# Counting the pairs of nodes in the edge loops of the message-passing layers instead of in the mixture of experts

**Profile.** One profiled execution on the slowest core, in us unless ns is written; L12 is line 12 of the kernel. 1 busy time (PEld: TensorE's weight loads), 2 busy tenths in 40 slices (PEclk: granted clock), 3 DMA queues, 4 the chain that ended last, 5 costly groups with the idle time before them and its releaser, 6 DMA issues. The chain is left out here.

```text
span 3572.1 us, 37227 instructions
## 1 busy us (share of the span) xinstructions
PE 3061.1 (86%) x8201; PEld 1257.1 (35%) x8201; DVE 2338.1 (65%) x3978; ACT 1255.9 (35%) x3844; POOL 1397.5 (39%) x1533
## 2 busy tenths in 40 slices
PE   3988888888887888887888888999999999978978
PEld 1333343222242222242222233444454444434434
DVE  7888855888846888837888835455417888982031
ACT  4666625444435444435444332222220001001010
POOL 5777724777715777706777600111110000020000
PEclk9999999999999999999999999899989999989955
DMA  6777725777726777717777601100000000000000
GB/s 203 211 210 210 210 78 172 211 210 211 210 59 208 211 210 210 211 38 221 210 211 211 193 3 39 27 15 15 15 24 13 12 24 12 12 27 0 0 30 4
DMA packets 153154, 411.03 MB, mean 115 GB/s; under 512 B 38006, under 2 KB 46657, under 8 KB 152902
## 3 DMA queue, kind: packets, MB, share of 16 engines
q0 software_dynamic: 109632, 358.78, 34.7%
q1 hardware_dynamic: 41977, 47.43, 4.4%
q10 hardware_dynamic: 1338, 2.62, 0.2%
HBM read 390.56 MB, written 13.54 MB: 113 GB/s over the span
## 5 line engine op out<-in xcount | busy, mean ns | idle before, releaser
L899 PE MATMUL sum_ps<-gathered_rows,one_hot_dst 128*128 128x512 f32 x2736 | 1423.7, 627 | 256.2 <-DVE gathered_rows L703 188.5
L675 POOL DMA_INDIRECT gathered_rows<-node_table,src_i x1368 | 1293.6, 946 | 709.5 <-issue 299.0
L703 DVE SCALAR_TENSOR_TENSOR gathered_rows<-we_ps,weight_neg,gathered_rows 128x512 f32<-128x512 f32 x1368 | 1013.5, 748 | 337.5 <-DMA gathered_rows<-node_table,src_i 326.0
L899 PEld LDWEIGHTS sum_ps<-gathered_rows,one_hot_dst 128*128 128x128 f32 x2736 | 435.7, 190 | 1110.1 <-issue 720.0
L832 ACT ACTIVATE one_hot_dst<-dst_distance 128x128 f32<-128x128 f32 x1368 | 422.5, 309 | 788.5 <-PE sum_ps L899 781.4
L824 ACT ACTIVATE dst_distance<-iota_dst,dst_neg 128x128 f32<-128x128 f32 x1368 | 527.8, 386 | 0.0
L715 DVE TENSOR_TENSOR agg<-sum_ps,agg 125x512 f32 x684 | 466.3, 682 | 16.0 <-PEq L902 14.5
L1610 PE MATMUL pair_ps<-pair_hot_src,pair_hot_dst 128*128 128x417 bf16 x1152 | 222.1, 341 | 14.8 <-DVE pair_counts L1708 14.3
L1769 POOL TENSOR_TENSOR edges_of_source<-pair_counts 125x1251 f32<-125x1251 f32 x1 | 2.8, 2823 | 574.5 <-POOLq L1547 574.5
L1699 DVE TENSOR_SCALAR pair_hot_src<-iota_src,src_f 128x1251 bf16<-128x1251 int16 x388 | 213.3, 550 | 0.0
L1666 ACT ACTIVATE x_normed<-mmm_ps,moe_b_now 128x500 f32<-128x500 f32 (+1 forms) x48 | 29.2, 609 | 448.7 <-PE mmm_ps L1592 448.7
(11 more groups left out here) (307 smaller groups left out, 2483.6 us busy)
## 6 DMA issues: line engine op xcount, KB each, us to landing
gathered_rows<-node_table,src_i POOLq DMA_INDIRECT x1368, 3.7
node_table<-xe SPq DMA_DIRECT2D x40, 256.0 KB, 2.0
gine_w<-in_L_gnn_W SPq DMA_DIRECT2D x8, 1024.0 KB, 13.9
moe_w<-in_L_ffn_W SPq DMA_DIRECT2D x16, 512.0 KB, 4.7
q_and_peak<-qT SPq DMA_DIRECT2D x8, 312.5 KB, 3.3
k_and_one<-kT SPq DMA_DIRECT2D x8, 312.5 KB, 4.4
out_x<-x_nodes SPq DMA_DIRECT2D x1, 1562.5 KB
x_nodes<-in_x ACTq DMA_DIRECT2D x1, 1280.0 KB, 9.7
```

The costliest lines, as they stand in the source:

```text
L675: gp.indirect_dma_start(out=rowsb[:, s, :], out_offset=None, in_=k.node_table[:, :], in_offset=bass.IndirectOffsetOnAxis(ap=k.src_i[:, t:t ...
L703: vec.scalar_tensor_tensor(rowsb[:, s, :], we_ps[:], k.weight_neg[:, t:t + 1], rowsb[:, s, :], ALU.mult, ALU.max).then_inc(mixed, 1)
L899: pe.matmul(sum_ps[g % BANKS][:], hot[:, s, :], rowsb[:, s, :], start=(j == 0), stop=(j == TG - 1)).then_inc(slot_free, 1)
```

**Timings so far.**

| what | value |
| --- | --- |
| time, median of 3 runs | 3564.92 us (3563.48 to 3572.76) |
| the profiled execution: its own time, its span | 3573.79 us, 3572.1 us |
| busy over the span: TensorE, VectorE, ScalarE, GpSimd | 3061.1, 2338.1, 1255.9, 1397.5 us |
| granted TensorE clock, mean (1.0 is full speed) | 0.943 |
| edge loop of the second layer, from 700 to 980 us: DMA share, rate | 0.74, 211 GB/s |
| the pair matmuls in the mixture, first to last start | 2688.1 to 3192.2 us |
| ScalarE's GELU in the mixture, 128 x 500 from PSUM (one in three is 128 x 250) | 609 ns mean |

**Reference program.**

```python
# N = 1250 nodes, D = 512, E = 41250 edges (src, dst)
edge_index = jnp.stack([src, dst])
x = x + gnn0(layernorm(x), edge_index, edge_weight1)      # 4 layers:
    # m = relu(x[src] + edge_attr @ We + be); agg = segment_sum(m, dst)
    # h = ((1 + eps) * x + agg) @ W1 + b1; h = relu(batchnorm(h)); x = relu(h @ W2 + b2)
x = x + ffn0(layernorm(x))     # causal attention, 8 heads; then a mixture of 8 experts, all of them used:
    # out = sum_e gate[:, e] * (gelu(y @ W1[e] + b1[e]) @ W2[e] + b2[e])
x = x + gnn1(layernorm(x), edge_index)
    # sums = segment_sum((x @ wn)[dst], src); counts = segment_sum(1, src)
    # x @ wc + sums / counts + bias
x = x + ffn1(layernorm(x))     # a small network on a few columns
```

**Modification.** The pairs are no longer counted in the mixture. They are counted in the edge loops of the last three layers, 30 groups of four tiles in each (90 in all), spread evenly: the loop has 171 groups of two edge tiles, and in four of each 5.7 of them one pair tile is done beside the edge tiles. For the sources ScalarE makes a row of signs, sign(2 i + 1 - 2 src), in bf16, one instruction of 1251 columns; VectorE makes the destination one-hot, times 0.5; TensorE multiplies them in three parts of 417 columns into three PSUM banks that the dense part uses otherwise. The product is half of a signed sum; VectorE copies its last column (half the number of edges of each destination in the group) and adds it and the product to a table of unsigned 16-bit integers, which so holds the running count of edges with a source up to i. The table is zeroed in the first layer's dense part, written to DRAM after the last loop, read back at the start of the mixture, and turned into counts there by ten subtractions of each column from the next. To make room, the gathered rows have 11 buffers instead of 12, `uT` shares the memory of `xe`, and the signs and pair one-hots lie in `hT`, which the edge loop does not use.

```diff
 def gine_layers(k):
-    SLOTS = 12
+    SLOTS = 11
+    STEPS = 3
+    PAIR_AT = [i * NG // GPL for i in range(GPL)]      # GPL = 30, NG = 171
+    FIRST_PAIRS = L - PAIR_LAYERS                      # 4 - 3
-        uT = k.sbuf("uT", [P, KC, N], F32, c)
+        uT = k.xe[:].rearrange("p b n -> p (b n)")[:, 0:KC * N].rearrange("p (c n) -> p c n", c=KC)
+        sums_of_pairs = k.sbuf("sums_of_pairs", [P, NB, NW], U16, c)
...
+                sp.wait_ge(pairs_added, NPG)
+                sp.dma_start(k.pair_sums, sums_of_pairs[:].rearrange("p b n -> p (b n)")).then_inc(pairs_sent, 16)
+                sp.wait_ge(pairs_sent, 16)
...
+                gp.iota(iota_s[:], [[2, NW]], base=1, channel_multiplier=0).then_inc(iota_set, 1)
...
+                def pair_block_at(p):
+                    return vec.value_load(k.block_n[0:1, p:p + 1], min_val=0, max_val=(NB - 1) * NW)
+
+                def pair_tile(u):                       # VectorE
+                    if u >= 4:
+                        vec.wait_ge(pair_multiplied, u - 3)
+                    vec.tensor_scalar(pair_hot[:, u % 4, :], k.iota_dst[:], k.pair_dst[:, u:u + 1], 0.5,
+                                      ALU.is_equal, ALU.mult).then_inc(pair_hot_set, 1)
+
+                def add_pairs(p, at):
+                    vec.wait_ge(pair_multiplied, TPG * (p + 1))
+                    vec.tensor_copy(pair_deg[:], pair_ps[:, 2, NWC - 1:NWC]).then_inc(pair_deg_set, 1)
+                    vec.wait_ge(pair_deg_set, p + 1)
+                    into = sums_of_pairs[0:NP].rearrange("p b n -> p (b n)")[:, ds(at, NW)].rearrange(
+                        "p (c n) -> p c n", c=3)
+                    vec.scalar_tensor_tensor(into, pair_ps, pair_deg[:, 0:1], into, ALU.add, ALU.add
+                                             ).then_inc(pairs_added, 1)
...
                     for g in range(NG + LAG):
                         if g < NG:
+                            if l >= FIRST_PAIRS:
+                                for i, g0 in enumerate(PAIR_AT):
+                                    if 0 <= g - g0 < TPG:
+                                        pair_tile(((l - FIRST_PAIRS) * GPL + i) * TPG + g - g0)
                             for t in range(g * TG, (g + 1) * TG):
                                 tile(l, t)
                         if g >= LAG:
                             add(l, g - LAG, at)
                             if g - LAG + 1 < NG:
                                 at = block_at(g - LAG + 1)
+                            if l >= FIRST_PAIRS:
+                                p = (l - FIRST_PAIRS) * GPL
+                                if g - LAG - 4 in PAIR_AT:
+                                    add_pairs(p + PAIR_AT.index(g - LAG - 4), pair_at)
+                                if g - LAG - 3 in PAIR_AT:
+                                    pair_at = pair_block_at(p + PAIR_AT.index(g - LAG - 3))
...
+                def pair_tile(u):                       # ScalarE, called before the one-hot of every second tile
+                    if u >= STEPS:
+                        act.wait_ge(pair_multiplied, u - STEPS + 1)
+                    act.activation(step[:, u % STEPS, :], iota_s[:], ACT.Sign, bias=k.pair_src_neg[:, u:u + 1]
+                                   ).then_inc(pair_ready, 1)
...
+                def count_pairs(u):                     # TensorE, called after sums(l, g)
+                    p, j = divmod(u, TPG)
+                    if j == 0:
+                        pe.wait_ge(pairs_added, p)
+                    pe.wait_ge(pair_ready, u + 1)
+                    pe.wait_ge(pair_hot_set, u + 1)
+                    for n in range(3):
+                        mm = pe.matmul(mm_ps[1 + n][:, 0:NWC], pair_hot[:, u % 4, :],
+                                       step[:, u % STEPS, n * NWC:(n + 1) * NWC], start=(j == 0), stop=(j == TPG - 1))
+                    mm.then_inc(pair_multiplied, 1)
...
+                        pe.wait_ge(added2, l * NB)      # ahead of each loop but the first
...
+                            pe.wait_ge(pairs_added, (l - FIRST_PAIRS + 1) * GPL)      # behind it
...
 def mixture(k):
...
+                sp.dma_start(pair_sums[:].rearrange("p b n -> p (b n)"), k.pair_sums).then_inc(pairs_loaded, 16)
...
-                            if GROUP_OF[n] is not None:
-                                count_pairs(e, GROUP_OF[n])
...
+                vec.wait_ge(pairs_loaded, 16)
+                for b in range(NB):
+                    vec.tensor_copy(k.pairs[:, b, 0:1], pair_sums[0:NP, b, 0:1]).then_inc(pairs_set, 1)
+                    vec.tensor_tensor(k.pairs[:, b, 1:NW], pair_sums[0:NP, b, 1:NW], pair_sums[0:NP, b, 0:NW - 1],
+                                      ALU.subtract).then_inc(pairs_set, 1)
                 with vec.Fori(0, EXPERTS // 2) as q:
                     for h in range(2):
                         e = 2 * q + h
                         for n, (kind, b) in enumerate(ITEMS):
-                            g = GROUP_OF[n]
-                            if g is not None:
-                                pair_hots(e * GPE + g + 1, (g + 1) % 2)
...
-                            if g is not None:
-                                add_pairs(e * GPE + g)
...
-                gp.memset(k.pairs[:], 0.0).then_inc(cleared, 1)
```

More of the change, by code:

```diff
@@ L9 @@
 I16 = mybir.dt.int16
+U16 = mybir.dt.uint16
 ALU = mybir.AluOpType
@@ L33 @@
 EXPERTS = 8
-GPE = -(-NPG // EXPERTS)
-NGW = GPE * EXPERTS + 1
-TW = NGW * TPG
+PAIR_LAYERS = 3
+GPL = NPG // PAIR_LAYERS
+assert GPL * PAIR_LAYERS == NPG
+TW = NPG * TPG
 FAR = 1.0e4
@@ L273, in _ @@
                 ch.step(gp.iota(k.block_n[0:1, T0 // TPG:NPG], [[NW, NB - 1]], base=NW, channel_multiplier=0))
-                ch.step(gp.memset(k.block_n[0:1, NPG:NGW], 0))
                 ch.step(gp.memset(one_of[:], 1.0))
@@ L379, in _ @@
                 for i, (out, scale) in enumerate(((k.src_i[:, 0:T0], 1.0), (k.dst_neg[:, 0:T0], -1.0),
-                                                  (k.dst_rel[:, 0:T0], 1.0), (k.weight_neg[:, 0:T0], -1.0),
-                                                  (k.src_f[:, 0:T0], 1.0))):
+                                                  (k.pair_dst[:, 0:T0], 1.0), (k.weight_neg[:, 0:T0], -1.0),
+                                                  (k.pair_src_neg[:, 0:T0], -2.0))):
                     act.wait_ge(tiles_turned, i + 1)
@@ L391, in _ @@
                                              (k.weight_neg[:, T0:T], 2 * a0, a0, -1.0),
-                                             (k.src_f[:, T0:T0 + a1], 3 * a0, a1, 1.0),
-                                             (k.dst_rel[:, T0:T0 + a1], 3 * a0 + a1, a1, 1.0)):
+                                             (k.pair_src_neg[:, T0:T0 + a1], 3 * a0, a1, -2.0),
+                                             (k.pair_dst[:, T0:T0 + a1], 3 * a0 + a1, a1, 1.0)):
                     act.activation(out, fix_ps[:, at:at + wide], ACT.Copy, scale=scale).then_inc(fix_out, 1)
@@ L555, in _ @@
                 ch.mark(vec.memset(k.weight_neg[:, T:T + 1], 0.0))
-                ch.mark(vec.memset(k.src_f[:, NPG * TPG:TW], 0.0))
-                ch.mark(vec.memset(k.dst_rel[:, NPG * TPG:TW], -1.0))
                 ch.wait()
@@ L563, in gine_layers @@
     nc, a = k.nc, k.a
-    SLOTS = 12
+    SLOTS = 11
     LAG = 2
+    NWC = NW // 3
+    STEPS = 3
+    PAIR_AT = [i * NG // GPL for i in range(GPL)]
+    FIRST_PAIRS = L - PAIR_LAYERS
     USES = [len(range(s, T, SLOTS)) for s in range(SLOTS)]
@@ L571, in gine_layers @@
         agg = k.sbuf("agg", [NP, NB, D], F32, c)
-        uT = k.sbuf("uT", [P, KC, N], F32, c)
         hT = k.sbuf("hT", [P, KC, N], F32, c)
+        uT = k.xe[:].rearrange("p b n -> p (b n)")[:, 0:KC * N].rearrange("p (c n) -> p c n", c=KC)
+        sums_of_pairs = k.sbuf("sums_of_pairs", [P, NB, NW], U16, c)
+        iota_s = k.sbuf("iota_src_odd", [P, NW], I16, c)
+        pair_deg = k.sbuf("pair_half_degree", [NP, 1], F32, c)
+        spare = hT[:].rearrange("p c n -> p (c n)")
+        step = spare[:, 0:STEPS * 640].bitcast(BF16).rearrange("p (s n) -> p s n", s=STEPS)[:, :, 0:NW]
+        pair_hot = spare[:, STEPS * 640:STEPS * 640 + 4 * 64].bitcast(BF16).rearrange("p (s n) -> p s n", s=4)
         xe, table_sent = k.xe, k.table_sent
@@ L596, in gine_layers @@
         sum_ps = [k.psum(f"sum_ps{i}", [P, BANK], F32, c) for i in range(BANKS)]
-        mm_ps = [k.psum(f"mm_ps{i}", [P, BANK], F32, c) for i in range(4)]
+        mm_all = k.psum("mm_ps", [P, 4 * BANK], F32, c)
+        mm_ps = [mm_all[:, i * BANK:(i + 1) * BANK] for i in range(4)]
+        pair_ps = mm_all[0:NP, BANK:4 * BANK].rearrange("p (c n) -> p c n", c=3)[:, :, 0:NWC]
         we_ps = k.psum("we_ps", [P, BANK], F32, c)
@@ L628, in gine_layers @@
         layer_over = S("layer_over")
+        iota_set, sums_cleared, pair_hot_set, pair_ready = S("pair_iota_set"), S("pair_sums_cleared"), S("pair_hot_set"), S("pair_ready")
```

(46 more changed lines are left out.)

**Effect.** Change in run time: -4.2%.

The changed kernel takes 3416.81 us (median, 3413.88 to 3418.09) against 3567.22 us for the kernel before: ratio 0.9576, 95% interval [0.9559, 0.9593]. It is faster by 150 us, and the time lies 8 us under the predicted range.

What follows compares the result with a forecast made beforehand. The prediction took TensorE to bound the mixture and VectorE, instead of GpSimd's gathers, the changed edge loops. It summed 3565 - 215 + 150 = 3500 us and forecast 3495 us, between 3425 and 3570.

Steps and rivals of the forecast that it cites:

- the predicted range: The whole kernel's time after the change: between 3425 and 3570 us, faster with chance 0.82.
- The gain in the mixture: Mixture, bound by TensorE: pair matmuls and the idle time before them go, taking about 215 us off the end.
- The loss in the loops: Last three edge loops: VectorE's added pair work makes it the bound, costing 50 us per layer, 150 us over three.
- So VectorE becomes the bound: Edge loops: VectorE's 12.4 us plus 3.0 to 3.4 us of new work per pair group exceeds the gathers' 14.2 us.
- TensorE takes the pair matmuls into its gaps: Edge loops: the cheap bf16 pair matmuls fit into TensorE's idle time; no cost was added for them.
- ScalarE just below the pace: Edge loops: ScalarE with its four sign steps needs 12.8 us per pair group, under the gathers' 14.2 us.
- The way to the other side: Edge loops: TensorE's waits, ScalarE's steps and VectorE's load add up to 17 us per 5.7 groups; kernel near 3600 us.
- the prediction's sum of 3500 us: Whole kernel: 3565 us before, less 215 us in the mixture, plus 150 us in the loops.

**Why the prediction failed in its size, though not in its direction.**

**The main cause.** Counting the pairs in the mixture cost 222 us there, TensorE's own time, and 7 us in the stages behind it; counting them in the edge loops costs 62 us there, and 11 us in the first dense part. That is the gain: 156 us between the two profiled executions, 150 us between the medians (3567.2 and 3416.8 us). With no count at all the kernel before took 3335 us, with its experts at 285 us instead of 507, as in the changed kernel. The 62 us in the loops are TensorE's: without its wait for its own matmuls at the end of each group of edge tiles the three loops took 426 to 429 us instead of 445 to 446 (425 in the kernel before), and the changed kernel 3360.8 us.

**The gain in the mixture: right.** The forecast was 215 us, from 222.1 us of pair matmuls and 14.8 us of idle time before them. Measured were 222.0 us, and 7.4 us more after the experts. About half of the 7.4 us come right behind the experts' last matmul, where VectorE before had its last pair one-hots and additions to finish (it began the layer norm 5.9 us after that matmul's start, and now after 2.1 us); the rest lies in two stages where the granted clock was a little higher (1.00 instead of 0.98, and 0.51 instead of 0.50), and was not followed up.

**The loss in the loops: wrong in size and in its engine.** The step that failed is "So VectorE becomes the bound, at 15.4 to 16.2 us instead of 14.2: by estimate 50 us per layer, 150 us over three". The loops lost 21 us per layer, 62 us in all. The step added up the durations of VectorE's instructions: 748 ns a tile, 681 ns an addition of a sum, 285 ns a one-hot. In the timeline these follow each other after 0.66, 0.60 and 0.20 us, because each begins about 0.08 us before the one ahead has ended. The kernel before showed it too: in its second loop, from 700 to 980 us, 224 tiles of 749 ns and 113 additions of 681 ns add up to 244.7 us, and VectorE was busy for 227.6 us. So VectorE's work for 5.7 groups is 13.5 us, not 15.4, and less than the 14.2 us that the gathers need. That the loops lost time all the same was luck for the forecast: with VectorE's work at 13.5 us its own reasoning gives no loss at all, and 3565 - 215 = 3350 us. With the pair one-hots taken away from VectorE, 0.8 us of those 13.5, the loops stayed at 444 to 445 us. The Trainium skill, on the page "VectorE: DVE Perf Modes", says in the section "The DRAIN you can't avoid" that the next operation does not start until the pipe is empty, but that one that is not held starts earlier, and gives the conditions in the section "Two Vector instructions with no wait between them"; the trace shows the early start, by the 0.08 us.

**The bound that was missed is TensorE.** The prediction said that TensorE takes the pair matmuls into its gaps, and put them at nothing; this step failed too. The gaps were small: in the kernel before a group of two edge tiles took TensorE at least 2.25 us of the gathers' 2.49, because at the end of each group it waited for its own matmuls before it told VectorE, which left it idle for 0.30 us. A group with a pair tile takes 2.71 us, so the 5.7 groups over which four pair tiles are spread, with the remaining waits, take 14.85 us, 21 us more per layer. Without that wait, with VectorE waiting for the matmuls' own semaphore, the changed kernel took 3360.8 us instead of 3416.8, and its loops 426 to 429 us instead of 445 to 446. The same edit in the kernel before did not shorten these loops (3566.7 us, loops 424 to 426 us): there the gathers set the pace and the wait lay in TensorE's slack. The Trainium skill, page "TensorE: Matmul & The Clock Gate", section "Step-by-step: what each phase is for", says that the drain of one matmul overlaps the fill of the next in a stream; the trace agrees in so far as the wait that breaks the stream costs 0.46 us a group, of which 0.30 us are idle time; how much of it is that drain no run here shows.

**ScalarE just below the pace: right.** The prediction put ScalarE at 12.8 us of the gathers' 14.2. A row of signs took 1.33 us (1.2 was the estimate), and with the signs left out the loops stayed at 444 to 446 us. In the changed kernel ScalarE stood waiting for free buffers for 77 us of 280.

**The way to the other side: half right.** The prediction's way to a slower kernel, near 3600 us, was that TensorE waits at the start of each pair group for VectorE's previous addition, and that this, ScalarE's signs and VectorE's load add up to 17 us for 5.7 groups. The waits are there (5.5 us over one loop, ahead of 9 of its 30 pair groups), but the engines' work overlaps: the 5.7 groups took 14.85 us.

**Not in the prediction:** zeroing the new table. Eight VectorE instructions between the batch statistics of the first layer cost 10.9 us, since the coefficients come last and TensorE waits for them; one GpSimd instruction of 10.5 us behind the first layer's gathers does the same, and the stretch is back at 95.6 us.

**Together:** 150 us of loss were forecast and 73 measured. These 77 us are most of the 83 us between the prediction's sum of 3500 us and the 3416.8 us measured. The gain was 14 us larger than its 215 us, and the profiled execution of the kernel before 7 us longer than the 3565 us that the sum starts from. Why the forecast of 3495 us lies 5 us under its own sum the prediction does not say.

**What to carry to other kernels.**

When work is put beside a loop, ask of every engine for its time from start to start in that loop, with its waits for its own results, and not only for its busy time or the durations of its instructions: VectorE's durations promised too much here, TensorE's busy time too little. A wait that an engine makes for itself cost nothing in the loops where another engine set the pace, and showed up when the slack was filled; letting the consumer wait on the matmul's own semaphore did the same without it. One-time work such as a zeroing belongs on an engine that is waiting, not between the steps of a chain that the next stage needs.

**What the runs showed of the hardware that was not expected.**

- VectorE's instructions overlap at their ends: 746 ns of duration, 0.66 us from start to start; 685 ns and 0.60 us; 292 ns and 0.20 us. The 217 tiles from 700 to 980 us sum to 161.9 us by their mean and 152.6 us of busy time.
- A short TensorE wait for its own matmuls cost 0.46 us for each group of two f32 matmuls (four records), of which 0.30 us show as idle time.
- VectorE zeroes 1251 columns of 16-bit integers in 1.10 us and 2502 in 2.14 us; GpSimd took 10.55 us for all 12510.
